# Turning normed rows by transposing transfers instead of TensorE, with keys and values in turn

**Trace summary.** How to read it: one execution, slowest core, us unless ns; L and a number is a source line. 1 busy time by engine, 2 the same in 40 slices (tenths; PEclk the granted TensorE clock), 3 DMA queues, 4 the chain that set the end, 5 groups by cost and what they waited for, 6 DMA issues and landing times.

```text
span 2886.8 us, 45727 instructions; the slowest of 8 cores (2876.5 to 2886.8 us)
## 1 busy us (share of the span) xinstructions
PE 2760.3 (96%) x14944; PEld 1423.8 (49%) x14944; DVE 1682.6 (58%) x2449; ACT 1092.5 (38%) x1654; POOL 65.6 (2%) x125
## 2 busy tenths in 40 slices
PE   5989999998999999999999899999999999999997
PEld 2457486487844444444334444444444444444443
DVE  5555565564356666666657756665675767433444
ACT  3223232232268888888843322333333321000003
POOL 0000000000000000000000000000000000000000
PEclk9999999999999999999999999999999999999998
DMA  8885595543433443322354645586654664645357
GB/s 205 184 228 158 151 246 190 188 176 103 154 95 98 109 117 89 99 88 81 120 140 146 132 88 96 100 163 106 118 121 88 131 140 155 145 102 114 69 131 269
DMA packets 75378, 392.12 MB, mean 136 GB/s; under 512 B 9360, under 2 KB 9360, under 8 KB 50064
## 3 DMA queue, kind: packets, MB, share of 16 engines
q0 software_dynamic: 17936, 166.21, 30.8%
q1 hardware_dynamic: 57216, 223.00, 22.1%
HBM read 449.93 MB, written 96.53 MB: 189 GB/s over the span
## 4 chain that ended last, share of the span: by engine, by line
PE 85%; DVE 6%; issue 3%; DMA 3%; ACT 2%; DVEq 0%; ACTq 0%; SPq 0%; POOLq 0%
PE ps L849 26%; PE ps L653 20%; PE ps L924 15%; PE ps L717 6%; PE ps L787 6%; PE ps L756 5%; PE ps L811 4%; ACT P L1048 2%; PE ps L611 1%; DVE R L1347 1%; PE ps L859 1%; DMA wk_bf<-raw 1%; DMA raw<-wvb 1%; DMA xf<-x_all 1%; PE ps L627 1%
## 5 line engine op out<-in xcount | busy, mean ns | idle before, releaser
L1048 ACT ACTIVATE P<-ps 128x1024 bf16<-128x1024 f32 x512 | 520.1, 1026 | 107.4 <-PE ps L717 65.3
L849 PE MATMUL ps<-YB,uraw 128*128 128x512 bf16 x1488 | 331.3, 379 | 0.0
L787 PE MATMUL ps<-P,VB 128*128 128x512 bf16 x1024 | 305.3, 380 | 14.4 <-DVE Oun L1321 13.0
L1007 ACT COPY sc<-ps 128x256 f32<-128x256 f32 (+1 forms) x258 | 112.8, 437 | 511.5 <-PE ps L653 503.7
L1109 ACT COPY us<-ps 128x512 f32<-128x512 f32 x192 | 112.5, 587 | 447.3 <-PE ps L849 447.3
L1347 DVE TENSOR_TENSOR R<-P,P 128x1024 bf16<-128x1024 bf16 x256 | 176.6, 691 | 174.2 <-ACT P L1048 167.3
L1485 DVE TENSOR_TENSOR us<-ps,us 128x512 f32<-128x512 f32 x192 | 131.1, 690 | 211.0 <-ACT us L1109 113.1
L849 PE MATMUL ps<-YT,uS 128*128 128x512 bf16 x1024 | 234.2, 382 | 3.1 <-DVE YT L1405 3.1
L717 PE MATMUL ps<-QT,km 128*128 128x512 bf16 x768 | 229.1, 380 | 4.6 <-ACT P L1048 2.7
L849 PEld LDWEIGHTS ps<-YB,uraw 128*128 128x128 bf16 x1488 | 145.6, 98 | 175.6
L924 PE MATMUL ps<-comb,hs 128*128 128x512 bf16 x896 | 226.0, 383 | 1.3 <-ACT hs L1099 1.3
(11 more groups left out here) (167 smaller groups left out, 3931.8 us busy)
## 6 DMA issues: line engine op xcount, KB each, us to landing
uraw<-w POOLq DMA_DIRECT2D x31, 2048.0 KB, 16.2
xf<-x_all SPq DMA_DIRECT2D x28, 1024.0 KB, 12.8
draw<-w2b POOLq DMA_DIRECT2D x13, 2048.0 KB, 13.6
raw<-wvb POOLq DMA_DIRECT2D x8, 2048.0 KB, 18.2
vd<-stg SPq DMA_DIRECT2D x16, 1024.0 KB, 5.7
raw<-wk_bf SPq DMA_DIRECT2D x8, 2048.0 KB, 11.0
raw<-wv_bf SPq DMA_DIRECT2D x8, 2048.0 KB, 10.8
VB<-vd SPq DMA_DIRECT2D x16, 1024.0 KB, 6.8
```

The lines of the kernel that those rows point to most:

```text
L787: last = e.matmul(bank(4 + hh), VB[h % 2][:, t * 128:(t + 1) * 128], P[m % 4][:, hh * 512:(hh + 1) * 512], start=(t == 0), stop=(t == TAU ...
L849: last = e.matmul(bank(b), left, token_part(p, YB, YT, kj, 0, 512), start=(p in ("P1", "P2", "P7") and kj == 0), stop=(kj == 7), skip_grou ...
L1007: e.copy(sc[which][j][:, 0:width], bank(b)[:, 0:width]).then_inc(s_cp, 1)
L1048: e.activation(P[m % 4][:, :], ps[m % 2][:, :], AF.Exp, bias=EXP_SHIFT, scale=EXP_SCALE).then_inc(s_exp, 1)
```

**Old kernel.**

| what | before |
|---|---|
| time, median of three runs | 2894.22 us |
| the profiled execution's own time | 2888.38 us |
| its span | 2886.8 us |
| PE busy | 2760.3 us (96%) |
| DVE busy | 1682.6 us (58%) |
| ACT busy | 1092.5 us (38%) |
| 0 to 80 us: PE busy, DMA share | 44.64 us, 0.81 |
| 80 to 200 us: PE busy, DMA share | 110.57 us, 0.92 |
| 200 to 350 us: PE busy, DMA share | 145.21 us, 0.50 |
| 350 to 500 us: PE busy, DMA share | 143.56 us, 0.77 |
| 500 to 620 us: PE busy, DMA share | 118.28 us, 0.53 |

**Task.**

```python
# x: (2, 4096, 2048) float32; 16 heads of 128; feed-forward width 8192
def attn(h):                        # h = layernorm(x)
    q, k, v = h @ wq.T + bq, h @ wk.T + bk, h @ wv.T + bv
    # four ring steps over the same keys and values: plain softmax attention
    return softmax(split(q) @ split(k).T / sqrt(128)) @ split(v) @ wo.T + bo

def ffn(h):                         # h = layernorm(x)
    hidden = silu(h @ W1.T) * (h @ W3.T)
    return fwht(hidden) @ W2.T      # Walsh-Hadamard transform over 8192

x = x + layernorm(attn(layernorm(x)))
x = x + layernorm(ffn(layernorm(x)))
```

**Modification.** The 24 row tiles of the three later groups and the first seven row tiles of `yn` are no longer turned by TensorE and copied by ScalarE. One transposing transfer from SyncE's queue turns each (128 x 2048 bf16, SBUF to SBUF) straight into its columns of `XB` or `YB`. The eight tiles of the first group and the last tile of `yn` stay with TensorE. Chunks of keys and of values now take turns within a group; the rows of the next group are normed two at a time, in chunks of keys only. The sums of tokens are made at the end of the group before, between the evictions and in four pieces, and the sums of weights are split around the last evictions of a chunk. At the start only the identity is loaded ahead of the rows; the first values' weights wait for the first row tile and come in two halves, and the plain values run half by half in a new order.

```diff
-CHUNKS = ([(n, kind, i) for n in range(3) for kind in "kv" for i in range(4) if (n, kind, i) != (0, "v", 0)]
-          + [(3, "v", i) for i in range(4)] + [(3, "qk", 0)])
+CHUNKS = ([(n, kind, i) for n in range(3) for i in range(4) for kind in "kv" if (n, kind, i) != (0, "v", 0)]
+          + [(3, "qk", 0)] + [(3, "v", i) for i in range(4)])
...
+        def row_columns(dst, i):
+            return dst.ap().rearrange("p (j t) -> p j t", t=SP)[:, :, i * 128:(i + 1) * 128]
...
-                e.dma_start(out=raw[1][:, :], in_=wvb[0]).then_inc(s_rawv, 16)
+                e.wait_ge(s_x[0], 16)
+                for f in range(2):
+                    e.dma_start(out=raw[1][:, f * 4096:(f + 1) * 4096], in_=wvb[0, :, f * 4096:(f + 1) * 4096]).then_inc(s_rawv[f], 16)
...
-                        for z in norms.get(c - POS[n] + 1, []):
+                    if n < 3 and kind == "k":
+                        for m in (8 * (n + 1) + 2 * i + 2, 8 * (n + 1) + 2 * i + 3):
+                            if m < 32:
+                                load_x(m)
+                        if n >= 1 and i == 0:
+                            chunk_done(e, POS[n] - 1)
+                        for z in (2 * i, 2 * i + 1):
                             m = 8 * (n + 1) + z
-                            if m >= 10:
-                                load_x(m)
+                            e.wait_ge(s_xn, m + 1)
+                            e.dma_start(out=row_columns(XB[(n + 1) % 2], z), in_=xn[m % 2][:, :], transpose=True).then_inc(s_xt[m % 2], 16)
...
+                        e.wait_ge(s_yn, i)
+                        e.dma_start(out=row_columns(YB, i - 1), in_=yn[:, :], transpose=True).then_inc(s_yt, 16)
...
+                x_transposes(0)
+                for m in range(1, 5):
                     x_transposes(m)
-                    if m == 1:
-                        e.wait_ge(s_rawv, 16)
-                    if m >= 1:
-                        plain_values(m - 1)
-                plain_values(7)
+                    plain_values(m - 1, (0,))
+                plain_values(0, (1,))
+                plain_values(1, (1,))
+                x_transposes(5)
+                plain_values(2, (1,))
+                plain_values(3, (1,))
+                plain_values(4, (0, 1))
+                x_transposes(6)
+                plain_values(5, (0, 1))
+                x_transposes(7)
+                plain_values(6, (0, 1))
+                plain_values(7, (0, 1))
...
-                    k = d - FIRST[POS[n]] - 2
-                    if n < 3 and 0 <= k < 8:
-                        x_transposes(8 * (n + 1) + k)
...
-                            if c == 1 and i >= 2:
-                                y_transposes(i - 2)
...
-                y_transposes(6)
...
                     for w in range(2):
                         total(w, 0, 2)
-                    k = d - FIRST[POS[n]]
-                    if n < 3 and 1 <= k < 9:
-                        x_stats(8 * (n + 1) + k - 1)
+                    if n < 3 and kind == "k":
+                        m = 8 * (n + 1) + 2 * i
+                        x_stats(m)
+                        x_stats(m + 1)
+                        x_norm(m)
+                        x_norm(m + 1)
                     for w in range(2):
                         total(w, 1, 6)
-                    if n < 3 and 1 <= k < 9:
-                        x_norm(8 * (n + 1) + k - 1)
-                    if d == LAST[c] and c + 1 < NC:
-                        weight_sums(c + 1)
+                    ahead = d == LAST[c] and c + 1 < NC
+                    if ahead:
+                        first_weights(c + 1)
+                    if group_ends:
+                        x_turned(e, n + 1)
+                        e.wait_ge(s_mm, PM * d + 10)
+                        token_sum(n + 1, 0)
                     for w in range(2):
                         total(w, 2, 12)
+                    if group_ends:
+                        token_sum(n + 1, 1)
+                        token_sum(n + 1, 2)
+                    if ahead:
+                        last_weights(c + 1)
+                    if group_ends:
+                        e.wait_ge(s_mm, PM * (d + 1))
+                        token_sum(n + 1, 3)
```

More of the change, by code:

```diff
@@ L246, in build_program @@
     with stack:
+        s_id = sem("s_id")
         s_const = sem("s_const")
@@ L256, in build_program @@
         s_xn = sem("s_xn")
-        s_rawv = sem("s_rawv")
+        s_rawv = [sem(f"s_rawv{i}") for i in range(2)]
         s_vp = sem("s_vp")
@@ L262, in build_program @@
         s_tev = sem("s_tev")
+        s_xt = [sem(f"s_xt{i}") for i in range(2)]
+        s_yt = sem("s_yt")
         s_T = sem("s_T")
@@ L270, in build_program @@
         s_vb = [sem(f"s_vb{i}") for i in range(2)]
-        s_rq = sem("s_rq")
+        s_rq = [sem(f"s_rq{i}") for i in range(2)]
         s_rk = sem("s_rk")
@@ L360, in keeps, with left @@
             return (n == 0 and kind == "k") or (n == 1 and kind == "v")
+        def left(e, kind, i):
+            c = CHUNKS.index((0 if kind == "k" else 1, kind, i))
+            e.wait_ge(s_ws[c % 2], ws_total[c])
         def raw_free(e, c):
@@ L368, in store_done @@
         def store_done(e, c):
-            e.wait_ge(s_st[c % 2], 16 * (c // 2 + 1))
+            e.wait_ge(s_st[c % 2], 16 * sum(1 for z in range(c + 1) if z % 2 == c % 2 and CHUNKS[z][1] != "qk"))
         def up_weights(e, f):
@@ L379, in last_halves, with x_turned @@
             return [(0, D)] if r < 7 else [(0, D // 2), (D // 2, D)]
+        def x_turned(e, n):
+            if n == 0:
+                e.wait_ge(s_tev, 32)
+            else:
+                for z in range(2):
+                    e.wait_ge(s_xt[z], 16 * 4 * n)
+        def row_columns(dst, i):
+            return dst.ap().rearrange("p (j t) -> p j t", t=SP)[:, :, i * 128:(i + 1) * 128]
         def hst_done(e, k):
@@ L405, in _ @@
                         chunk_done(e, POS[3] - 1)
-                        e.dma_start(out=qraw[0][:, :], in_=wqb[1]).then_inc(s_rq, 16)
+                        e.dma_start(out=qraw[0][:, :], in_=wqb[1]).then_inc(s_rq[0], 16)
                 for b in range(2, NB, 2):
@@ L411, in _ @@
                         e.wait_ge(s_pj, 7 * (b - 1))
-                    e.dma_start(out=qraw[1][:, :], in_=wqb[b // 2 + 1]).then_inc(s_rq, 16)
+                    e.dma_start(out=qraw[1][:, :], in_=wqb[b // 2 + 1]).then_inc(s_rq[b // 2 % 2], 16)
                     if b < 10:
@@ L459, in _ @@
             def _(e):
-                e.dma_start(out=sb_ident[:, :], in_=consts[:, 0:128]).then_inc(s_const, 16)
-                e.dma_start(out=sb_h128[:, :], in_=consts[:, 128:256]).then_inc(s_const, 16)
-                e.dma_start(out=sb_bcol[:, :], in_=bcols).then_inc(s_const, 16)
+                e.dma_start(out=sb_ident[:, :], in_=consts[:, 0:128]).then_inc(s_id, 16)
                 def load_x(m):
@@ L470, in _ @@
                 for m in range(10):
+                    if m == 6:
+                        e.dma_start(out=sb_h128[:, :], in_=consts[:, 128:256]).then_inc(s_const, 16)
+                        e.dma_start(out=sb_bcol[:, :], in_=bcols).then_inc(s_const, 16)
                     load_x(m)
@@ L474, in _ @@
                             in_=stg[1].ap().rearrange("p (h k) -> p h k", h=4)).then_inc(s_stv, 16)
-                norms = {1: [0], 2: [1], 3: [2], 4: [3, 4], 5: [5, 6], 6: [7]}
                 for c, (n, kind, i) in enumerate(CHUNKS):
@@ L484, in _ @@
                             e.dma_start(out=wv_bf[i], in_=raw[c % 2][:, :]).then_inc(s_ws[c % 2], 16)
-                    if n < 3:
-                        for z in norms.get(c - POS[n] + 1, []):
+                    if n < 3 and kind == "k":
[5 more added lines that the diff above has]
+                        for z in (2 * i, 2 * i + 1):
                             m = 8 * (n + 1) + z
-                            if m >= 10:
-                                load_x(m)
+                            e.wait_ge(s_xn, m + 1)
+                            e.dma_start(out=row_columns(XB[(n + 1) % 2], z), in_=xn[m % 2][:, :], transpose=True).then_inc(s_xt[m % 2], 16)
                     if kind != "qk":
@@ L502, in _ @@
                         zn, zkind, zi = CHUNKS[z]
+                        left(e, "v" if zkind == "v" else "k", zi)
                         if zkind == "k":
@@ L514, in _ @@
                             e.dma_start(out=km[h][:, :], in_=kd[h]).then_inc(s_km[h], 16)
[L516 to L520, removed]
+                    if c == NC - 2:
+                        store_done(e, NC - 4)
+                        store_done(e, NC - 2)
+                        e.wait_ge(s_stv, 16)
+                        e.dma_start(out=VB[0][:, :], in_=vd[0]).then_inc(s_vb[0], 16)
+                store_done(e, NC - 1)
+                e.dma_start(out=VB[1][:, :], in_=vd[1]).then_inc(s_vb[1], 16)
                 def load_k(b):
@@ L617, in x_transposes, with plain_values @@
```

(110 more changed lines are left out.)

**Forecast.** TensorE was taken to bound the kernel; 27.6 + 14 + 8 + 3 - 8 = 45 us saved, from 2894 to about 2849 us, range 2826 to 2880 us.

**After the run.** Change in run time: +2.2%.

The changed kernel took 2968.11 us (median), against 2902.71 us of the kernel before in the same comparison; run against run it is 1.0215 times as long, with a 95% interval of 1.0157 to 1.0272: slower by about 62 us. In the profiled execution the spans of the eight cores now lie far apart, 2857.1 to 2966.8 us, where before they lay within 10 us.

What follows compares the result with a forecast made beforehand.

Steps and rivals of the forecast that it cites:

- Turning leaves TensorE: Projections and output projection: 31 tiles off TensorE at 0.89 us each save 27.6 us, 21.4 and 6.2 us respectively.
- Waits for evictions of values come back: Projections: norms move into key chunks, so 14 of TensorE's 17.9 us waiting for VectorE's evictions of values are regained.
- The start: Before the first matmul: the first row tile loads alone at first, saving 8 of 30.7 us.
- Sums of tokens: Projections: making sums of tokens ahead of the group's end saves about 3 us.
- More waiting for weights: 80 to 200 us: transposing transfers and paired row loads enter a DMA share of 0.92, costing 8 us more.
- a chunk's time, some 24 us, to land: Transposing transfers outside the busy 80 to 200 us stretch: each has some 24 us to land.
- The way to the other side: Twelve key chunks and output projection: slow transfers hold DMA 20 us and more, 7 us lost per chunk, 2925 us; 0.06.

**Why the prediction was wrong.**

The main cause: while the first group of rows is projected, the first two pairs of transposing transfers (two row tiles each, one behind the other) are in flight together with weight loads of GpSimd's queue that cast float32 to bf16, and they starve each other. Such a pair took 35 to 101 us of SyncE's queue, where later pairs took at most 22.7 us, and on the slowest core the first load beside it took 83.9 us instead of about 17. VectorE waited 75.9 us at a stretch for the `xn` buffer that a transfer was reading, its evictions stood behind that, and TensorE lost 72.7 us at once. In all it lost 92.0 us to evictions of keys and 46.8 us to weights on that core. With waits added that only keep the two kinds of transfer apart, the kernel took 2853.1 to 2881.1 us, where the changed kernel took 2930.1 to 2968.4; with the eight tiles of the first group turned by TensorE, 2840.3 to 2862.3 us; without transposition but with the same 256-byte pieces, 2852.6 and 2857.7 us. Why the third pair, also beside a casting load, took no more than 22.7 us is open.

Point by point:

- **Turning leaves TensorE: 31 tiles x 0.89 = 27.6 us. Right.** PE's busy time fell from 2760.3 to 2732.9 us. In the output projection 343 matmuls now run in 74.19 us without a break, 13.8 us for a row tile's 64, where rows before were 14.71 us apart.
- **Waits for evictions of values come back, 14 us of 17.9. Right, and more.** In the changed kernel TensorE's waits for values' evictions (L1300) are 1.3 us in all in the projections, so 16.6 us came back.
- **The start, 8 us. Too large.** The first matmul moved from 30.68 to 16.68 us, but the projections begin at 70.42 instead of about 73.6 us: 3 us. TensorE then waited for tiles again, 3.39, 3.93 and 2.57 us at a time, so the row tiles behind the first one set the pace.
- **Sums of tokens, 3 us. About right.** TensorE waited 4.0 us for these sums before and not at all after.
- **More waiting for weights, allowed at 8 us. This is the step that failed.** I treated a transposing transfer as 512 KB more in a stretch whose DMA share was 0.92, and priced it as a plain one. The wait for weights alone was 46.8 us, and more came by two ways that the sum did not have. `xn` is held by the transfer, VectorE works in order, and TensorE's evictions are behind the norm: 72.7 us. SyncE's queue is held as well, so a store of keys behind the second pair left late and an eviction waited for its buffer: 14.3 us. I had also given each other transfer a chunk's time, some 24 us, to land; that held from the third pair on, which kept the queue for at most 22.7 us, and from the second group on for about 9 to 13 us.
- **The way to the other side was the right kind of event in the wrong place.** I gave 6% to transposing transfers that hold the DMA for over 20 us each, with 7 us lost in every one of twelve key chunks, and 2925 us. Nearly all was lost in the first two key chunks instead, and TensorE's longest wait was 72.7 us. That this 2925 us lies nearer the measured time than the forecast is luck.

The sum on the slowest cores of the two profiles: waits in the projections' matmuls rose from 33.9 us (17.9 + 6.1 + 5.9 + 4.0) to 146.2 us (92.0 + 46.8 + 3.4 + 2.2 + 1.3 + 0.5), 112.3 more; 27.6 us of matmuls and 3.2 us at the start are gone; that makes 81.5, and the spans differ by 80.0 us. A slower clock after the stalls is not in that sum: the granted clock was 0.69 of full speed on average from 80 to 200 us (0.96 before) and 0.50, the lower of its two levels (1.2 GHz), from 184 to 190 us, after 72.71 us without a matmul. The sixteen matmuls behind that wait took 6.49 us where such a group otherwise takes 3.62; with the groups behind the next two long waits (9.52 us instead of 7.07, 6.09 instead of 3.62) that is 7.8 us. What balanced them I did not follow, so the agreement to 1.5 us is in part luck.

The Trainium skill, "Advanced Engine Details and Errata", section "X-Bar Transpose (TRN2)", says that transposing DMAs on this chip are as fast as regular ones. The trace of the changed kernel agrees where no casting load is beside them: the seven transfers of `yn` landed in 5.9 us (median) for 512 KB, and plain transfers of 512 KB (`rinvb<-rsd`) in 5.5 us. Beside a casting load the first two took 75.4 us (median). The Trainium skill, "DMA: Bandwidth & Descriptors", section "Rules for kernel authors", says that a transpose next to ordinary DMAs needs nothing. For the time this case measured otherwise: the waits that keep the transposing transfers and the casting loads apart were worth about 90 us.

**What to carry to other kernels.**

A transposing transfer is not priced by its bytes: look which other queue has a transfer in flight at that moment, and either order the two by semaphores or leave that tile to TensorE. Before moving work from a bounding engine to the DMA, follow the buffer that the transfer holds: here it was a buffer that an in-order engine must refill before it can do the evictions that the bounding engine waits for. When one stage of a kernel has such a neighbour in flight and another has none, make the change by stages: with only the 23 transfers outside the first group this kernel is 1.6% faster than before, with the eight inside it as well 2.15% slower.

**What the runs showed of the hardware that I had not expected.**

- A transposing transfer of 512 KB that lands in 3.8 to 5.9 us goes at 89 to 138 GB/s, a casting load of 2 MB in 17.3 us at 121 GB/s. Together on the slowest core they moved 32 GB/s from 107 to 180 us, at a DMA share of 1.28; before the change a share of 0.92 went with 217 GB/s (80 to 200 us). A busy share does not say how much gets through.
- The harm is uneven: one program, one execution, and the first pair took 43.6 us on one core and 96.3 on another. A trace of core 6 alone would have shown less than half of it; the spread of 110 us between cores that had been within 10 us of each other was the sign to look for.
- The same 256-byte pieces without transposition left SyncE's queue beside the casting load in 16 to 32 us a pair, with rows of `x` queued ahead of them, and the load took 18 to 20 us. So it is not small packets alone.
- A starved transfer holds the queue that issues it as well: SyncE's queue spent 96.34 us on two transposing transfers, and the store behind them (`kd<-stg`) was issued at 184.06 us.
